# Cross-attention on one core: exponentials of two key tiles added on GpSimd and VectorE ahead of the row sums

## The diff under test

The exponentials of key tiles 2r and 2r+1 are added in place (`pt[2r+1] += pt[2r]`) once the values matmuls have read both; GpSimd adds heads 0 to 2 (128x1536 elements), VectorE head 3 (128x512). TensorE then visits the sums twice a tile, after slot 11 and after slot 3 of the following step, where it visited them four times before. ScalarE reads the sums at slot 4 of the step after, where it read them at slot 12. SyncE stores the sums after the stack, row and value loads of a step instead of ahead of them. VectorE's statistics, variance and normalise move to slots 0, 1 and 6. The last tile's sums are inverted in place in two halves, with no trip to memory.

```diff
-                    if old:
-                        store_sums(back(g, s, 3, NS))
                     if not tail:
                         ... strips(ahead 1), load_rows(ahead 3), load of vt
                     if old:
+                        store_sums(back(g, s, 3, NS))
                         load_few(back(g, s, 3, NS))
...
+                def add(t, r):                                  # GpSimd; VectorE has the same with slice(POOLED, HH)
+                    pool.wait_ge(val_ok, 2 * t + r + 1)
+                    a, b = pair(pt, r, slice(0, POOLED))        # pt[:, 2r+1, heads], pt[:, 2r, heads]; POOLED = 3
+                    pool.tensor_tensor(a, a, b, ALU.add).then_inc(add_ok, 1)
...
                     if more:
+                        invert(*ahead(g, s, 2))
+                    if two_back:
+                        add(k - 2, 0)
+                    if more:
                         low(1, *ahead(g, s, 2))
-                        invert(*ahead(g, s, 2))
-                    if known(first, s, 4) and not (tail and s >= 4):
+                    if known(first, s, 4) and not (tail and s >= 3):
                         scale(g, s, k, first)
+                    if two_back:
+                        add(k - 2, 1)
                     if more:
                         low(0, *ahead(g, s, 2))
...
+                SUMS = {11: (2, 0), 3: (3, 1)}
+                def sums(k, s, first, d, r):
+                    i = 2 * r + 1
+                    pe.wait_ge(add_ok, 2 * (k - d) + r + 1)
+                    pe.wait_ge(vadd_ok, 2 * (k - d) + r + 1)
                     for h in range(HH):
-                        mm = pe.matmul(b_sum[c, :], sh.onesf[:, :], pt[:, i, h, :], start=(i == 0),
-                                       stop=(i == KT - 1), tile_position=(0, XD * h))
+                        mm = pe.matmul(b_sum[c, :], sh.onesf[:, :], pt[:, i, h, :], start=(r == 0),
+                                       stop=(r == 1), tile_position=(0, XD * h))
...
-                                act.wait_ge(sum_ok, KT * (k - d - 1) + i + 1)
+                                n = 2 * (k - d - 1) + i // 2 + 1
+                                if i % 2:
+                                    act.wait_ge(sum_ok, n)
+                                else:
+                                    act.wait_ge(add_ok, n)
+                                    act.wait_ge(vadd_ok, n)
...
-                            if m == 2:
+                            if m == 0:
                                 statistics(*t)
-                            if m == 4:
+                            if m == 1:
                                 aggregate(*t)
                                 variance(*t)
-                            if m == 8:
+                            if m == 6:
                                 normalise(*t)
+                        if POOLED < HH and m in (4, 12) and known(first, s, 2) and not (tail and s >= 2):
+                            add(k - 2, m // 8)
...
+                for i in range(2):                              # VectorE, last tile
+                    dve.reciprocal(rsum[:, p, c], ssum[:, p, c]).then_inc(recip_ok, 1)
```

More of the change, by code:

```diff
@@ L1192, in cross_attention @@
     HALF_M = NM // 2
+    LAST = NS * ROUNDS - 1
+    POOLED = 3
     NF = HH * E // P
@@ L1242, in cross_attention @@
         t_ok, exp_ok = sem("scores_t_ready"), sem("exp_ready")
-        val_ok, sum_ok = sem("values_ready"), sem("sums_ready")
+        val_ok, sum_ok = sem("value_pairs_done"), sem("sum_pairs_done")
+        add_ok, vadd_ok = sem("pair_added_pool"), sem("pair_added_dve")
         pv_rd, sum_rd = sem("values_read"), sem("sums_read")
@@ L1281, in slot, with pair @@
             return d, m
+        def pair(pt, r, heads):
+            return pt[:, 2 * r + 1, heads, :], pt[:, 2 * r, heads, :]
         def strips(eng, g, s, which=(1, 0)):
@@ L1339, in step @@
                     k = NS * g + s
-                    old = known(first, s, 3) and not (tail and s >= 3)
-                    if known(first, s, 4) and not (tail and s >= 4):
+                    old = known(first, s, 3) and not (tail and s >= 2)
+                    if known(first, s, 4) and not (tail and s >= 3):
                         load_inverses(back(g, s, 4, NS))
-                    if old:
-                        store_sums(back(g, s, 3, NS))
                     if not tail:
@@ L1372, in _ @@
                 strips(sp, 0, 1)
-                straight(step, NS, ROUNDS, 4)
+                straight(step, NS, ROUNDS, 3)
                 for i in range(2):
-                    sp.wait_ge(o_st[i], 16 * NS * ROUNDS // 2)
+                    c = slice(i * E // 2, (i + 1) * E // 2)
+                    sp.wait_ge(o_ok, LAST + i + 1)
+                    sp.dma_start(sh.d_x2[LAST * P:(LAST + 1) * P, c], o[:, LAST % 2, c]).then_inc(o_st[LAST % 2], 16)
+                sp.wait_ge(o_st[0], 16 * NS * ROUNDS // 2)
+                sp.wait_ge(o_st[1], 16 * (NS * ROUNDS // 2 + 1))
             @block.gpsimd
@@ L1414, in step @@
                     if more:
+                        invert(*ahead(g, s, 2))
+                    two_back = known(first, s, 2) and not (tail and s >= 2)
+                    if two_back:
+                        add(k - 2, 0)
+                    if more:
                         low(1, *ahead(g, s, 2))
-                        invert(*ahead(g, s, 2))
-                    if known(first, s, 4) and not (tail and s >= 4):
+                    if known(first, s, 4) and not (tail and s >= 3):
                         scale(g, s, k, first)
+                    if two_back:
+                        add(k - 2, 1)
                     if more:
@@ L1422, in _ @@
                 pool.memset(mrow[:, :, :], 0.0).then_inc(mrow_set, 1)
-                straight(step, NS, ROUNDS, 4)
+                straight(step, NS, ROUNDS, 3)
+                p = LAST % 2
+                pool.wait_ge(pv_rd, LAST + 1)
+                pool.wait_ge(o_st[p], 16 * (LAST // 2))
+                for i in range(2):
+                    c = slice(i * E // 2, (i + 1) * E // 2)
+                    pool.wait_ge(recip_ok, LAST + i + 1)
+                    pool.tensor_tensor(o[:, p, c], pv[:, p, c], rsum[:, p, c], ALU.mult).then_inc(scaled_ok, 1)
+                    pool.wait_ge(scaled_ok, LAST + i + 1)
+                    pool.tensor_tensor(o[:, p, c], o[:, p, c], sh.acc[:, LAST - HT, c], ALU.add).then_inc(o_ok, 1)
             @block.tensor
@@ L1462, in values @@
                                        stop=(i == KT - 1), tile_position=(0, XD * h))
-                    if i == KT - 1:
+                    if i % 2:
                         mm.then_inc(val_ok, 1)
-                def sums(k, s, first, d, i):
-                    if i == 0 and known(first, s, d + 1):
+                SUMS = {11: (2, 0), 3: (3, 1)}
+                def sums(k, s, first, d, r):
+                    if r == 0 and known(first, s, d + 1):
                         pe.wait_ge(sum_rd, k - d)
+                    i = 2 * r + 1
+                    pe.wait_ge(add_ok, 2 * (k - d) + r + 1)
+                    if POOLED < HH:
+                        pe.wait_ge(vadd_ok, 2 * (k - d) + r + 1)
                     for h in range(HH):
                         c = slice(XD * h, XD * (h + 1))
-                        mm = pe.matmul(b_sum[c, :], sh.onesf[:, :], pt[:, i, h, :], start=(i == 0),
-                                       stop=(i == KT - 1), tile_position=(0, XD * h))
+                        mm = pe.matmul(b_sum[c, :], sh.onesf[:, :], pt[:, i, h, :], start=(r == 0),
+                                       stop=(r == 1), tile_position=(0, XD * h))
                     mm.then_inc(sum_ok, 1)
@@ L1483, in step @@
                             scores(k, s, first, *at)
-                        if j % HH in (1, 3):
+                        if j % HH == 1:
                             d, i = (2, j // HH + 1) if j < 3 * HH else (1, 0)
                             if known(first, s, d) and not (tail and s >= d):
[L1487 to L1490, removed]
+                                values(k, g, s, first, d, i)
+                        if j in SUMS:
+                            d, r = SUMS[j]
+                            if known(first, s, d) and not (tail and s >= d):
+                                sums(k, s, first, d, r)
                         if j == 2 and known(first, s, 1) and not (tail and s >= 1):
@@ L1497, in step @@
                             mm.then_inc(m_ok, 1)
-                straight(step, NS, ROUNDS, 2)
+                straight(step, NS, ROUNDS, 3)
             @block.scalar
@@ L1514, in read_values @@
                 def read_values(k, s, first):
-                    act.wait_ge(val_ok, k - 1)
+                    act.wait_ge(val_ok, 2 * (k - 1))
                     if known(first, s, 4):
@@ L1521, in read_sums @@
                 def read_sums(k, g, s, first):
[L1523 to L1526, removed]
```

(27 more changed lines are left out.)

## The program it belongs to

```python
def _L0_xattn_ref(q, k, v):
    N_HEAD = 8
    b, d, m = q.shape                  # 8, 256, 512
    c = v.shape[1]
    h = N_HEAD
    qh = q.reshape(b * h, d // h, m)   # 64 heads of 32 x 512
    kh = k.reshape(b * h, d // h, -1)
    vh = v.reshape(b * h, c // h, -1)
    scale = 1.0 / jnp.sqrt(jnp.asarray(d // h, dtype=q.dtype))
    qk = jnp.einsum('bdm,bdn->bmn', qh, kh) * scale
    sm = jax.nn.softmax(qk, axis=-1)
    ret = jnp.einsum('bmn,bcn->bcm', sm, vh)
    return ret.reshape(b, c, m)
...
x = x + _L0_attn_ref(_layernorm(x, axis=-1), ...)
x = x + _L0_xattn_ref(_layernorm(x, axis=-1), ctx_2048, ctx_2048)
x = x + _L0_ffn_ref(_layernorm(x, axis=-1), ...)
```

## Baseline

| | us |
|---|---|
| median time | 2204.82 |
| profiled execution, its own time | 2207.68 |
| span of that execution | 2206.0 |
| TensorE busy over the span | 2038.4 (92%) |
| first and last row-sum matmul (L1472) | 1739.8, 2020.4 |
| 1850 to 1900 us: TensorE, VectorE, ScalarE, GpSimd busy | 49.92, 36.09, 38.04, 16.16 of 50 |
| 1850 to 1900 us: DMA engines' mean busy share | 0.83 |
| a group of eight 32-column matmul records on the timeline (L1472 or L1461) | 1.07 |
| VectorE: maxima reduction L1604; statistics L1564; normalise L1585 | 0.686; 0.683; 0.542 |
| VectorE addition of 128x768 f32 in an earlier phase (L1146) | 1.079 |
| last tile: sums read by ScalarE (start), stored (issue), last output store (issue) | 2021.01, 2021.63, 2032.58 |

### One profiled run, no edit

How to read it: one execution, slowest core, us unless ns; L and a number is a source line. 1 busy time by engine, 2 the same in 40 slices (tenths; PEclk the granted TensorE clock), 3 DMA queues, 4 the chain that set the end, 5 groups by cost and what they waited for, 6 DMA issues and landing times. The chain is left out here.

```text
span 2206.0 us, 28741 instructions
## 1 busy us (share of the span) xinstructions
PE 2038.4 (92%) x9864; PEld 1549.9 (70%) x9864; DVE 1468.3 (67%) x2205; ACT 1259.6 (57%) x2499; POOL 886.4 (40%) x691
## 2 busy tenths in 40 slices
PE   5898968999999999988999999999997899996798
PEld 4676857888888888876888888888885333331677
DVE  5886856676776776765776776777773767761653
ACT  3454546565665665654665665665662467774432
POOL 1232433543543543543535535535533123321542
PEclk9999989999999999999999999999998799998899
DMA  5142324121223221242521223311213768762523
GB/s 156 52 148 74 96 85 139 53 79 51 63 91 96 63 76 54 62 125 96 153 77 53 82 57 97 96 56 55 82 39 95 200 192 229 213 181 65 171 90 102
DMA packets 197839, 222.97 MB, mean 101 GB/s; under 512 B 17984, under 2 KB 124608, under 8 KB 197440
## 3 DMA queue, kind: packets, MB, share of 16 engines
q1 hardware_dynamic: 197264, 220.36, 33.9%
q10 hardware_dynamic: 432, 0.79, 0.2%
HBM read 176.53 MB, written 44.56 MB: 100 GB/s over the span
## 5 line engine op out<-in xcount | busy, mean ns | idle before, releaser
L1096 DVE SCALAR_TENSOR_TENSOR s_cb<-s_b_hs,convp,s_cb 128x510 f32<-128x510 f32 (+2 forms) x384 | 286.8, 747 | 358.2 <-ACT s_cb L973 348.3
L1044 POOL TENSOR_TENSOR s_h_lo<-s_hf,s_h_hi 128x512 fp32r<-128x512 f32 x128 | 170.5, 1332 | 419.6 <-ACT s_h_hi L982 419.4
L973 ACT ACTIVATE s_cb<-s_b_hs,convp 128x512 f32<-128x512 f32 x128 | 99.4, 776 | 342.0 <-PE s_b_hs L171 341.9
L1029 POOL TENSOR_TENSOR s_w_lo<-s_raw,s_w_hi 128x512 fp32r<-128x512 f32 x128 | 196.5, 1556 | 152.3 <-ACT s_w_hi L942 152.2
L1604 DVE TENSOR_REDUCE x_mx<-x_b_s 128x1 f32<-128x512 f32 x256 | 168.3, 686 | 89.2 <-PE x_b_s L1435 88.7
L961 ACT ACTIVATE s_lm<-s_csl,cs 128x128 f32<-128x128 f32 x512 | 199.9, 390 | 0.0
L1539 ACT ACTIVATE x_pt<-x_b_t 128x512 f32<-128x512 f32 x256 | 148.2, 597 | 78.4 <-PE x_b_t L1448 74.6
L597 DVE SCALAR_TENSOR_TENSOR b_cb<-b_pin,convp,b_cb 128x510 f32<-128x510 f32 (+2 forms) x192 | 142.8, 744 | 51.7 <-ACT b_cb L510 47.1
L171 PE MATMUL s_b_hs<-x_hi,s_w_hi 128*128 128x512 f32 x512 | 141.9, 399 | 38.1 <-POOL s_w_lo L1029 16.5
L874 PE MATMUL s_b_out<-s_o_hi,s_h_hi 128*128 128x512 f32 x504 | 150.4, 420 | 8.5 <-DVE acc L1084 8.5
L918 PE MATMUL s_b_y<-s_lm,s_xt 128*128 128x256 f32 x512 | 152.3, 379 | 0.0
(11 more groups left out here) (216 smaller groups left out, 4734.2 us busy)
## 6 DMA issues: line engine op xcount, KB each, us to landing
s_raw<-in_winT SPq DMA_DIRECT2D x128, 256.0 KB, 4.3
s_csl<-decay_rows SPq DMA_DIRECT2D x128, 256.0 KB, 3.7
s_raw<-in_woutT SPq DMA_DIRECT2D x64, 256.0 KB, 4.2
cbt_rows<-b_cbt SPq DMA_DIRECT2D x16, 768.0 KB, 4.1
s_cbt<-cbt_rows SPq DMA_DIRECT2D x32, 384.0 KB, 5.1
b_raw<-in_winT SPq DMA_DIRECT2D x32, 256.0 KB, 4.9
x_stack_q<-query_hi SPq DMA_DIRECT2D x32, 256.0 KB, 5.8
m_raw<-in_gu SPq DMA_DIRECT2D x32, 256.0 KB, 3.0
```

The costliest lines, as they stand in the source:

```text
L1029: pool.tensor_tensor(w, src, hi.bitcast(F32), ALU.subtract).then_inc(lo_ok, 1)
L1044: pool.tensor_tensor(h_lo[:, s2 // HPG, s2 % HPG, :], hf[:, s2 % 2, :], h_hi[:, s2 // HPG, s2 % HPG, :].bitcast(F32), ALU.subtract).then_i ...
L1096: dve.scalar_tensor_tensor(out=o, in0=two(b_hs[s % 2][:, :])[:, :, 0:S - d], scalar=sh.convp[:, bass.ds(j, 1), CTAPS - 1 - d], in1=o, op0= ...
```

## Expected

The prediction took TensorE, busy 49.92 of 50 us, to set attention's pace. It summed 0.9 us x 15 steps = 13 us plus 2 us at the end to reach 2190 us, range 2179 to 2206.

## Measured

The edit cost 1.3% of the run time.

The changed kernel took 2232.2 us (median of 4 runs, 2230.16 to 2235.56) against 2203.61 us for the kernel before in the same comparison. The ratio is 1.0132, 95% interval 1.0114 to 1.0149: slower by 28.6 us. The profiled execution has a span of 2233.7 us, 27.7 us above the 2206.0 us of before.

What follows compares the result with a forecast made beforehand.

Steps and rivals of the forecast that it cites:

- a step of 16.6 us: Attention's repeated step, expected to shrink from about 17.5 us, with VectorE returning part of TensorE's 1.7 us.
- GpSimd has room: GpSimd in each step: an addition over three heads takes 3.8 us, two raise its step from 5.7 to 13.2 us.
- The gain of 1.7 us a step: TensorE in each attention step: two visits to the sums removed, each leaving a 0.84 us gap.
- the sum: The forecast's total: 0.9 us x 15 steps = 13 us, plus 2 us at the end, giving 2190 us.
- The ring of DMA through SyncE's order: Sums stored behind loads: closes at about 16.6 us; 1.3 us later gives 17.9 us steps, 2211 us; slower overall 0.13.
- The end of attention: Last tile: loses an 11 us trip, gains an addition (3.8 us), a visit and long reciprocals; net perhaps 2 us.

## Afterwards

### Why the prediction was wrong

The prediction said 2190 us, 1.7 us of TensorE's time freed in each step of 17.5 us and a step of 16.6 us. Measured were 2232.2 us and, over eleven steps, 20.0 us a step in place of 17.6.

**The main cause: the additions on GpSimd make VectorE stand, and TensorE with it.** VectorE's addition of two SBUF operands and its normalise, when they start while GpSimd works, last until GpSimd's running instruction ends, and TensorE, which needs VectorE to free a bank of maxima, waits behind them (27.1 us from 1780 to 1980 us, 1.7 before). With GpSimd's addition cut to 16 columns a head and all of VectorE's work kept, the kernel took 2214.2 us, 18.0 of the 28.6 us back, VectorE's normalise fell from 1.52 to 0.53 us and TensorE's wait from 27.1 to 12.1 us. With VectorE's own addition cut to 16 columns instead it took 2225.6 us, and the cut addition still took 1.51 us beside GpSimd against 0.17 us away from it. It isn't the added work itself: cutting VectorE's addition as well, on top of GpSimd's, won nothing more (2216.9 us, and full-clock steps of 17.9 us either way). The prediction priced VectorE's addition at 0.7 us and the normalise at 0.54 us, from rows in which GpSimd wasn't adding; they took 2.03 and 1.52 us in slots 4 and 6. This is the step that failed first: the prices hold away from GpSimd (0.68 us for the addition), and what GpSimd would be doing beside them was not looked at. The Trainium skill, page "SBUF — State Buffer", section "Who interferes with whom", states that the one pair of SBUF ports that VectorE and GpSimd share is an exclusive lock, which the first to issue holds for its whole instruction, and that a reduction never contends. The traces agree: the ends of the cut addition and of GpSimd's lie 0.03 us apart, and the reductions took 680 ns against 686, though these read PSUM and so don't test one that reads SBUF. Nor did every operation in SBUF stand: an inversion of 128x16 took 0.24 us in the middle of GpSimd's addition.

**"GpSimd has room" was true and beside the point.** Its addition took 3.47 us (forecast 3.8), it was busy 32 of 50 us and the exponentials got their buffer in time in the changed kernel: from 1780 to 1980 us ScalarE waited for TensorE alone. But each microsecond of GpSimd in slots 4 to 6 was one in which VectorE's addition or normalise might stand, and VectorE lies on the path: TensorE may be only two maxima ahead of it.

**The forecast held the clock at full.** TensorE idled about 0.96 and 1.30 us behind VectorE in each of the nine steps with all their loads, and in seven stretches of the steps the granted clock fell from 1.00 to its lower level, in one of them right behind 8 us with 5.85 us of work; a visit there took 1.93 us instead of 1.07. Of the 25.9 us that eleven steps lost, about 11 are the 1.24 us by which a full-clock step is longer (18.9 us against 17.6), nine times; about 14, an estimate by difference, are what the six steps with half clock took beyond 18.9 us (20.4 to 21.9); the last two steps, with fewer loads, make up the remaining 1. Of the 1.24 us, 1.0 went with GpSimd's addition (17.9 us). With the normalise moved three slots later and nothing left out, two stretches were left and the kernel took 2221.3 us.

**The gain of 1.7 us a step was overstated even without the additions.** With both cut to 16 columns the kernel took 2216.9 us, still slower than before. Of the two visits taken out, the one at the end of the step paid 0.74 us of the 0.84 forecast. The one in slots 6 to 7 paid 0.7 us and gave back more: ScalarE, which the sum left out altogether, has copies of the maxima between its exponentials there and now the read of the sums as well, works 5.3 us without a gap, and TensorE waits 0.80 us for it. A further 0.5 us is lost by slot 4; there VectorE's statistics now stand between the reductions of slots 0 and 1, for which TensorE waits at slot 3. No run moved them back, so that cause is read from the order of the rows alone. So a step at full clock took 17.9 us, and 17.4 us with the read moved to slot 7. TensorE's 49.92 busy us of 50 had hidden that ScalarE was just keeping pace in those slots: it worked 5.6 us without a gap there before as well. At 0.2 us a step the full-clock steps hold only some 2 of the 14.7 us by which this kernel is slower than the kernel before timed beside it; how the rest splits between half clock and waits for the sums was not separated by a run, and stays open.

**The ring of DMA through SyncE's order, the prediction's strongest way to the other side, was not the cause.** It gave 2211 us for the case that the sums come back so late that VectorE stands for them. The kernel came out slower, but VectorE never waited for the returning sums from 1780 to 1980 us. It was the next limit in several of the other kernels, where VectorE stood for the sums: 5.0 us in that stretch with the normalise moved, 6.1 us with both additions short and 13.4 us with all heads on GpSimd and the normalise moved. With GpSimd's addition alone cut it didn't stand for them.

**The end of attention** was forecast to win 2 us and lost 1.3, measured from the last step's maxima to the next phase's first load. The reciprocals took 1.7 us for each half, the last addition 3.86, and the last visit ran at half clock, 1.94 us.

### What to carry to other kernels

Before work is moved to an idle engine, ask what that engine holds while it works: here VectorE's additions of two SBUF operands and its normalise lasted until GpSimd's instruction was over, 2.03 us in place of 0.68 behind an addition of 3.47 us, while an inversion of 128x16 did not. It matters wherever VectorE paces TensorE. Where TensorE is busy throughout, removing work from it wins only what the engine feeding the same slots leaves free, slot by slot, and in this kernel its clock fell in six of nine steps once it idled twice a step. Take durations from rows in which the neighbours were doing what they will do after the change.

### What the runs showed of the hardware that was not expected

- A VectorE addition of 128x16 took 0.17 us alone and 1.51 us when it started under a GpSimd addition of 3.47 us; its record shows it as busy all that time, so standing is seen only in its length.
- An inversion of 128x16 in SBUF took 0.24 us when it started 0.5 us into a GpSimd addition of 3.86 us: it didn't stand.
- The blocking goes both ways: GpSimd's 128x512 low half took 1.72 us behind VectorE's full addition, 1.27 us behind the one cut to 16 columns.
- TensorE's granted clock went to its lower level though the engine had idled no longer than 1.32 us at a time; in three of nine steps with the same two gaps (about 0.96 and 1.30 us) it stayed at 1.00. Why six steps fell and three didn't, the traces don't show.
